# Row chunks of the adjacency matrix stored in HBM as four strips of 1024 columns

## What was changed

The array `rows` gets another shape: where a chunk was stored as 128 rows of 4096 columns, one after the other, it is stored as four strips, each of 128 rows of 1024 columns. One row of a chunk is 16 KiB; it was one run of 16 KiB and is now four runs of 4 KiB, 512 KiB apart. A chunk is still 2 MiB in one piece, and it lands in the same place of the ring. A chunk of 512 columns of the last panel reads half of a strip's rows.

```diff
+STRIP = 1024
+STRIPS = CHUNK // STRIP
...
-    rows = nc.dram_tensor("rows", [FAR, CHUNKS, P, CHUNK], F32, kind="ExternalInput").ap()
+    rows = nc.dram_tensor("rows", [FAR, CHUNKS, STRIPS, P, STRIP], F32, kind="ExternalInput").ap()
...
-                    sp.dma_start(row_ring[:, n % SLOTS, 0:columns.stop - columns.start], rows[j, half, :, columns])\
-                        .then_inc(rows_in[n % SLOTS], 16)
+                    width = columns.stop - columns.start
+                    if width >= STRIP:
+                        strips = slice(columns.start // STRIP, columns.stop // STRIP)
+                        sp.dma_start(row_ring[:, n % SLOTS, 0:width].rearrange("p (s w) -> p s w", w=STRIP),
+                                     rows[j, half, strips, :, :].transpose([1, 0, 2])).then_inc(rows_in[n % SLOTS], 16)
+                    else:
+                        start = columns.start % STRIP
+                        sp.dma_start(row_ring[:, n % SLOTS, 0:width],
+                                     rows[j, half, columns.start // STRIP, :, start:start + width])\
+                            .then_inc(rows_in[n % SLOTS], 16)
...
-            "rows": np.ascontiguousarray(far_rows.transpose(0, 2, 1, 3)),
+            "rows": np.ascontiguousarray(far_rows.transpose(0, 2, 3, 1, 4)),
```

More of the change, by code:

```diff
@@ L456 @@
         far = np.delete(np.arange(N // P), own)
-        far_rows = np.delete(adj.reshape(CORES, OWN, P, CHUNKS, CHUNK), core, axis=0).reshape(FAR, P, CHUNKS, CHUNK)
+        far_rows = np.delete(adj.reshape(CORES, OWN, P, N), core, axis=0).reshape(FAR, P, CHUNKS, STRIPS, STRIP)
         columns = adj[core * OWN_ROWS:(core + 1) * OWN_ROWS].reshape(OWN_ROWS, N // P, P).transpose(1, 2, 0)
```

## What the kernel has to compute

```python
def _L0_gnn_ref(x, adj, W, b):
    EPS = 1e-08
    deg = adj.sum(axis=1)
    dis = (deg + EPS) ** (-0.5)
    a_norm = dis[:, None] * adj * dis[None, :]
    h = a_norm @ x
    return h @ W.T + b
x = _layernorm(x + _L0_gnn_ref(x, adj, L0_gnn_W, L0_gnn_b), axis=-1)
```

## Baseline

| | |
|---|---|
| time, median of 3 runs | 837.23 us |
| profiled execution: span of the slowest core (836.1 to 846.4 us over the cores) | 846.4 us |
| busy: PE / VectorE / ScalarE / GpSimd | 43% / 32% / 30% / 23% |
| HBM read, written | 277.22 MB, 1.05 MB: 329 GB/s over the span |
| DMA packets | 25940 |
| a row load of 2048 KB, issue to landing | 26.4 us, x111 |
| a column load of 640 KB, issue to landing | 27.9 us, x53 |

### Profiler output for the unedited kernel

How to read it: one execution, slowest core, us unless ns; L and a number is a source line. 1 busy time by engine, 2 the same in 40 slices (tenths; PEclk the granted TensorE clock), 3 DMA queues, 4 the chain that set the end, 5 groups by cost and what they waited for, 6 DMA issues and landing times.

```text
span 846.4 us, 3158 instructions; the slowest of 8 cores (836.1 to 846.4 us)
## 1 busy us (share of the span) xinstructions
PE 363.0 (43%) x612; PEld 156.2 (18%) x612; DVE 273.3 (32%) x200; ACT 256.2 (30%) x302; POOL 191.1 (23%) x137
## 2 busy tenths in 40 slices
PE   0205353544334343525243444334352524369875
PEld 0102121211111111112111211111110201134354
DVE  0033232333333333323233333333332323343345
ACT  0033232323333333323232333333332323253344
POOL 0992212121212121121212121212121121230001
PEclk9857658565867775667668565857667675669988
DMA  8999999999999999999999999999999999999992
GB/s 276 337 336 342 335 339 340 338 342 332 344 339 341 341 340 334 338 335 339 340 342 332 340 337 344 335 334 341 339 337 341 327 334 341 331 340 340 339 297 80
DMA packets 25940, 278.48 MB, mean 329 GB/s; under 512 B 2880, under 2 KB 3008, under 8 KB 11328
## 3 DMA queue, kind: packets, MB, share of 16 engines
q1 hardware_dynamic: 25488, 277.49, 97.2%
q10 hardware_dynamic: 432, 0.79, 0.3%
HBM read 277.22 MB, written 1.05 MB: 329 GB/s over the span
## 4 chain that ended last, share of the span: by engine, by line
DMA 87%; DVE 8%; SPq 3%; issue 1%; PE 1%; ACT 0%; POOL 0%; DVEq 0%; ACTq 0%; POOLq 0%
DMA row_ring<-rows 87%; DVE sums L330 8%; SPq L195 2%; SPq L208 1%; PE ps L436 1%; SPq L200 0%; POOL rstd L271 0%; DVEq L329 0%; ACT res L316 0%; POOL dis L239 0%; ACT tail_y L295 0%; ACT row_ring L285 0%; DVE res L383 0%; SPq L207 0%; DVE stats L352 0%
## 5 line engine op out<-in xcount | busy, mean ns | idle before, releaser
L393 PE MATMUL ps<-col_ring 128*128 128x512 f32 x424 | 305.4, 887 | 445.6 <-ACT col_ring L295 445.6
L330 DVE TENSOR_REDUCE sums<-row_ring 128x1 f32<-128x2048 f32 (+2 forms) x115 | 256.4, 2230 | 527.6 <-DMA row_ring<-rows 527.6
L285 ACT ACTIVATE row_ring<-row_ring 128x2048 f32<-128x2048 f32 (+2 forms) x115 | 214.6, 1866 | 530.5 <-DMA row_ring<-rows 530.3
L235 POOL TENSOR_TENSOR col_sum<-col_sum,col_ring 128x1024 f32<-128x1024 f32 x56 | 131.1, 2340 | 537.5 <-DMA col_ring<-far_colx 536.3
L393 PEld LDWEIGHTS ps<-col_ring 128*128 128x128 f32 x424 | 119.1, 295 | 630.9 <-issue 630.9
L239 POOL TENSOR_TENSOR dis<-deg,minus_half 128x1 f32<-128x1 f32 x56 | 30.7, 549 | 85.0 <-DVE deg L336 85.0
L393 PE MATMUL ps<-own 128*128 128x512 f32 x64 | 27.6, 592 | 0.0
L295 ACT ACTIVATE col_ring<-col_ring,dis 128x256 f32<-128x256 f32 x53 | 26.1, 493 | 4.0 <-POOL dis L239 4.0
L285 ACT ACTIVATION_READ_ACCUMULATOR row_ring<-row_ring 128x1 f32 x115 | 21.4, 186 | 0.0
L403 PE MATMUL ps<-wt_sb,xt_sb 128*128 128x256 f32 x12 | 5.4, 644 | 25.7 <-DMA xt_sb<-tail_xt 25.7
L285 ACT ACT_TABLE_LOAD x1 | 1.3, 1283 | 46.3 <-DMA row_ring<-rows 46.3
(11 more groups left out here) (29 smaller groups left out, 40.2 us busy)
## 6 DMA issues: line engine op xcount, KB each, us to landing
row_ring<-rows SPq DMA_DIRECT2D x111, 2048.0 KB, 26.4
col_ring<-far_colx SPq DMA_DIRECT2D x53, 640.0 KB, 27.9
own<-own_colx SPq DMA_DIRECT2D x2, 2560.0 KB, 16.3
col_ring<-far_colx SPq DMA_DIRECT2D x3, 512.0 KB, 27.1
row_ring<-rows SPq DMA_DIRECT2D x1, 1024.0 KB, 16.6
out<-res SPq DMA_DIRECT2D x4, 256.0 KB, 2.1
row_ring<-rows SPq DMA_DIRECT2D x1, 512.0 KB, 12.6
row_ring<-rows SPq DMA_DIRECT2D x2, 256.0 KB, 5.4
```

Of the source, the lines that this page charges most:

```text
L235: pool.tensor_tensor(col_sum[:, :], col_sum[:, :], col(j), ALU.add).then_inc(col_sum_done, 1)
L285: act.activation(part, part, ACT.Copy, accum_out=sums[:, j, 1 + 2 * c:2 + 2 * c])\
L330: dve.tensor_reduce(sums[:, j, 2 + 2 * c:3 + 2 * c], row_ring[:, n % SLOTS, width // 2:width], AX_X, ALU.add).then_inc(dve_summed, 1)
L393: ins = pe.matmul(h_ps(h, i), x[:, h * P:(h + 1) * P], columns[:, i * BANK:(i + 1) * BANK], start=first, stop=last)
```

## On the chip

New time over old: 1.0232, so slower.

| | before | after |
|---|---|---|
| time, median | 837.88 us (834.73 to 838.57, 4 runs) | 857.41 us (856.93 to 857.86, 4 runs) |
| ratio, 95% interval | | 1.0232 (1.0208 to 1.0257) |
| profiled execution, span over the cores | 836.1 to 846.4 us | 852.5 to 855.6 us |
| DMA packets of the core | 25940 | 68692 |

The account below looks back on a forecast made before the run. The prediction took the transfers to bound the kernel: bytes over rate, then the end after the last chunk. Smaller row packets would cost 30 us (867 us) in full; a fifth, 6 us, gave 843 us, range 816 to 872.

Parts of the forecast that it names:

- The transfers bound the kernel: Whole kernel: time is bytes over rate plus the end after the last chunk; row loads 87% of the chain, 338 GB/s.
- The count of packets rises by about 42,600: Row loads: a 2048 KB load goes from 128 packets of 16 KiB to 512 of 4 KiB, with no byte more.
- The price of it, 30 us if all were paid: Row chunks at 326 GB/s, read from column loads at 22 to 32 us, take 721 us for 691: 867 us.
- That only a fifth of it would be paid, 6 us: Row loads: full engines and cores sharing memory set the rate behind the packets, so 6 us shows: 843 us.
- The way to the other side, 818 us by 4 KiB pieces that spread better over the memory: Row loads: engines 32 KiB apart spread better over banks, 350 GB/s for 340, 818 us; faster by over 0.5%: chance 0.27.

## Afterwards

### Why the prediction named the right cost and got wrong how much of it would show

**The transfers bound the kernel, so the time is bytes over rate: right.** Row loads are 87% of the chain that ended last before and after, the DMA engines are busy all the time, and between 100 and 400 us the eight cores went from 338 to 341 GB/s to 333 to 335.

**The count of packets rises by about 42,600, and that is a cost: right.** This is the main cause. The page has 25940 packets before and 68692 after. An undisturbed packet takes 611 ns for 16 KiB and 159 ns for 4 KiB, so four of the small take 636 ns, 25 ns more. Each of the 16 engines has 888 rows of a chunk to move, which makes 22 us. Put another way, a packet costs its engine about 9 ns besides its bytes, and 2672 packets more for each engine make 24 us. Cutting the rows into 4 KiB packets with the HBM layout left as it was gave the whole loss (861.0 us beside 840.3, ratio 1.0249, where the change itself has 1.0232), and the loss follows the count:

| packets of a row chunk | more packets per engine | at 9 ns each | by undisturbed packets | measured loss |
|---|---|---|---|---|
| 8 KiB, two strips | 888 | 8.0 us | 6.2 us | 5.7 us (0.66%) |
| 4 KiB, the change | 2672 | 24.0 us | 22.3 us | 19.5 us (2.32%) |
| 4 KiB, in the place of before | 2664 | 24.0 us | 22.2 us | 20.7 us (2.49%) |
| 2 KiB, eight strips | 6248 | 56.2 us | 54.4 us | 47.9 us (5.69%) |

The fourth column is what the undisturbed times themselves give (two packets of 309 ns, four of 159 or eight of 84 for one of 611); being read to about a nanosecond, they leave the 6.2 us uncertain by two.

**The price of it, 30 us if all were paid: too high by a quarter to a third, from a poor reading.** It came from one stretch of 10 us with column packets at 326 GB/s. After the change the same stretch, again nearly all column packets, ran at 334. The records of single packets in the trace of before already held the 159, 196 and 611 ns, and give 22 to 24 us without that scatter.

**That only a fifth of it would be paid, 6 us: this step failed.** The prediction took it that, with full engines and cores that share memory, the rate is set behind the packets, and so hides their cost. Between 71 and 86% of the added time reached the end at 9 ns a packet, or 88 to 93% by the undisturbed times, in all four kernels. The records of the packets show how: before, a 16 KiB packet took 763.5 ns on average, 152 ns more than undisturbed. Had memory set the rate behind the packets, packets with more time of their own would have waited that much less. They didn't: the wait per 16 KiB of row data was 152 ns before, 153 with 8 KiB packets, 152 with the change and 148 with 2 KiB packets, equal to within the 5 ns by which one execution differs from another, while the packets' own time grew by up to 61 ns. The packet's own time and the wait add up. An engine that is sometimes held up isn't an engine that has time to spare. The part of the added time that didn't reach the end (7 to 12%, or 14 to 29% at 9 ns a packet) isn't accounted for: with the change the column packets got faster (250.9 to 228.3 ns, 9.6 us of engine time), but with the rows cut in the place of before they did not (253.8 ns), at nearly the same time.

The Trainium skill, "DMA: Bandwidth & Descriptors", section "Bandwidth" ("Where 436 GB/s comes from"), puts the limit of a load from HBM at about 358 GB/s for a core when both cores of a memory stream, and has the memory side bind, ahead of the 435 GB/s of the ports into SBUF. If that limit alone set the rate, engines at 338 GB/s would have time to spare and some nanoseconds more would be hidden. No run shows such hiding: the rate followed the packets' own time down, to 333 GB/s with 4 KiB and 319 with 2 KiB. One port's share by that page, an estimate of 435.2 over 16 or 27.2 GB/s, the trace does bear out: 8192 bytes more (309 to 611 ns) took 302 ns, 27.1 GB/s.

**The way to the other side, 818 us by 4 KiB pieces that spread better over the memory: nothing of it.** The wait of a packet was the same with the 4 KiB pieces in strips and with the rows in their old place (152 and 150 ns per 16 KiB). The distances that the prediction had for this, 32 KiB between engines where it was 128, take it that an engine moves eight neighbouring rows of a chunk, which no run shows.

**A rival that the prediction didn't have: the full queue.** SyncE's waits for a free slot fell from 695 us to 255 us, and issuing a column load took 7 us where it had taken half a microsecond. It looks like a new bottleneck, and isn't: with 2 KiB packets the waits were gone altogether (14.5 us), and the DMA engines were still 99% busy; with 8 KiB packets they were nearly those of before (681 us), and a loss of 0.66% (0.41 to 0.91) remained.

### What to carry to other kernels

Where DMA engines are busy all the time, price a change of packet size by packets per engine times the fixed time, read from undisturbed packets of two sizes, and expect most of it in the end time even where packets also wait beyond their own time, as here. From 16 KiB to 8 KiB it was 0.7%, to 4 KiB 2.3%, to 2 KiB 5.7%. An issuing engine that spent its time issuing, and no longer waiting for free slots, was no loss here while the DMA share stayed at 1.00.

### What the runs showed of the hardware that wasn't expected

**The fixed time of a packet.** It is about 9 ns: 2 KiB take 84 ns, 4 KiB 159 and 8 KiB 309, so twice the bytes take 9 ns less than twice the time (7 ns less from 8 KiB to the 611 ns of 16 KiB). The 4-byte packets, of which each load has 16, take just these 9 ns.

**The form of a load can halve the rate.** The same 16 KiB packets, but with an HBM side of 16 groups of 8 rows that doesn't merge into one run of 128, took 1412 to 1430 us for 840 to 844, with the rows in their old order and a gap after each eight as well as in another order, padded or not. Between 100 and 700 us of the reordered kernel the median 16 KiB packet took 1171 to 1246 ns by core, twice the 611 ns, and the median 4-byte packet 15 to 20 for 9. The form is what the three share, while their places in HBM differ; no run has this form with every row just where it was. The doubling fits pairs of engines that share something all the time; what, no run here separates. The Trainium skill, "DMA: Bandwidth & Descriptors", section "The descriptor swizzle", shows for a plain 128-partition transfer that each engine writes four partitions and four more 32 further on, which keeps it on one port into SBUF. If this load was split into 16 groups of eight neighbouring partitions instead, pairs of engines would share their ports, and that could double the packet times; neither the split nor this cause was tried.
